# A graph-network kernel: a dense edge-weight matrix for 28 of 98 destination tiles, and 93 of 128 gather groups in the attention stage

**Profile.** One profiled execution on the slowest core, in us unless ns is written; L12 is line 12 of the kernel. 1 busy time (PEld: TensorE's weight loads), 2 busy tenths in 40 slices (PEclk: granted clock), 3 DMA queues, 4 the chain that ended last, 5 costly groups with the idle time before them and its releaser, 6 DMA issues.

```text
span 7535.1 us, 162540 instructions
## 1 busy us (share of the span) xinstructions
PE 5135.2 (68%) x62923; PEld 4645.7 (62%) x62923; DVE 2909.4 (39%) x5206; ACT 1256.8 (17%) x1584; POOL 3567.2 (47%) x3558
## 2 busy tenths in 40 slices
PE   7999999984444444444466346666656666999999
PEld 6999979982222222222255236566656656999999
DVE  7999941121111111111188534444444443211111
ACT  4777730000000000000066100000000000000000
POOL 2111100007777777777775477777777773000000
PEclk9999999996666666666699667777777777999999
DMA  4444438874333333333376124334334444899898
GB/s 144 181 183 183 183 133 272 279 221 114 91 97 93 95 97 91 97 94 94 90 240 194 45 50 107 105 96 113 106 95 113 105 104 121 267 292 288 289 299 271
DMA packets 559751, 1154.83 MB, mean 153 GB/s; under 512 B 155246, under 2 KB 367216, under 8 KB 546464
## 3 DMA queue, kind: packets, MB, share of 16 engines
q1 hardware_dynamic: 234592, 791.28, 32.7%
q10 hardware_dynamic: 215808, 242.43, 9.9%
q0 software_dynamic: 108896, 114.33, 8.0%
HBM read 898.83 MB, written 248.88 MB: 152 GB/s over the span
## 4 chain that ended last, share of the span: by engine, by line
POOL 37%; PE 30%; issue 19%; DVE 8%; ACT 2%; DMA 2%; DVEq 1%; POOLq 0%; SPq 0%; ACTq 0%; PEldq 0%
POOL gath L389 37%; PE banks L916 21%; DVE area L791 2%; PE banks L844 2%; PE banks L1020 2%; DVE gath L792 1%; DMA gath<-tab_l,idx 1%; PE banks L830 1%; DVE area L2026 1%; DVE gath L794 1%; ACT gath L1482 1%; DVE oneh L792 1%; ACT banks L1479 1%; PE banks L1010 1%; PE banks L1557 1%
## 5 line engine op out<-in xcount | busy, mean ns | idle before, releaser
L389 POOL DMA_INDIRECT gath<-tab_l,idx x3328 | 3143.3, 945 | 1724.9 <-issue 1716.1
L1656 PE MATMUL banks<-area,ones 128*128 128x448 f32 (+1 forms) x1040 | 675.2, 822 | 1202.7 <-DVE area L1968 1201.8
L1020 PE MATMUL banks<-oneh,gath 128*64 128x128 f32 x3328 | 682.8, 398 | 840.7 <-DMA gath<-tab_l,idx 800.2
L1656 PEld LDWEIGHTS banks<-area,ones 128*128 128x128 f32 x1040 | 307.7, 311 | 1528.9 <-issue 1528.3
L1020 PEld LDWEIGHTS banks<-oneh,gath 128*64 128x64 f32 x3328 | 645.6, 216 | 863.1 <-DMA gath<-tab_l,idx 822.2
L1968 DVE TENSOR_TENSOR area<-gath,banks 128x448 f32<-128x448 f32 (+1 forms) x256 | 138.9, 584 | 1658.8 <-DMA gath<-tab_l,idx 1646.4
L880 ACT CAST wide<-banks 128x784 uint16<-128x784 f32 x784 | 651.4, 859 | 228.3 <-PE banks L830 228.3
L844 PE MATMUL banks<-feat,wide 128*128 128x129 f16 x9604 | 671.4, 220 | 0.3 <-ACT wide L880 0.3
L844 PEld LDWEIGHTS banks<-feat,wide 128*128 128x128 fp8e4 x9604 | 606.6, 97 | 0.8 <-issue 0.5
L916 PE MATMUL banks<-wide,gath 128*128 128x128 f16 x9604 | 556.6, 220 | 4.9 <-DVE wide L690 2.6
L1093 DVE TENSOR_SCALAR oneh<-banks,group_w 128x128 f32<-128x128 f32 x1664 | 542.5, 405 | 33.6 <-DVE group_w L1089 33.1
(11 more groups left out here) (277 smaller groups left out, 6394.6 us busy)
## 6 DMA issues: line engine op xcount, KB each, us to landing
gath<-counts SPq DMA_DIRECT2D x294, 784.0 KB, 4.6
oneh<-counts SPq DMA_DIRECT2D x294, 784.0 KB, 4.6
counts<-wide SPq DMA_DIRECT2D x98, 1568.0 KB, 5.2
gath<-counts ACTq DMA_DIRECT2D x98, 784.0 KB, 4.8
area<-counts ACTq DMA_DIRECT2D x98, 784.0 KB, 4.9
area<-edge_feat SPq DMA_DIRECT2D x128, 448.0 KB, 4.3
gath<-tab_l,idx POOLq DMA_INDIRECT x3328
edge_h<-area ACTq DMA_DIRECT2D x128, 416.0 KB, 5.1
```

Source lines behind the costliest of these rows:

```text
L389: pool.indirect_dma_start(out=to[:, h, c, 0:H], out_offset=None, in_=table[:, :], in_offset=bass.IndirectOffsetOnAxis(ap=idx[:, slot, c:c ...
L1020: last = T.matmul(window[h][0:H, :], near[:, h, c, :], oneh[:, h, c, :], start=(c == 0), stop=(c == C - 1))
L1656: ins = T.matmul(bank[n][:, 0:(hi - lo) * H], ones[:, :], src[:, lo:hi, :].rearrange("p c f -> p (c f)"), start=first and lo == 0, stop=la ...
```

**Old kernel.**

| what | us |
|---|---|
| median of three executions | 7529.03 |
| lowest, highest | 7525.8, 7532.95 |
| profiled execution, span of its profile | 7535.1 |
| busy: TensorE, GpSimd, VectorE, ScalarE | 5135.2, 3567.2, 2909.4, 1256.8 |

**Reference program.**

```python
def _L1_gnn_ref(...):                        # the edge stage
    msg = _mlp(jnp.concatenate([x[row], edge_attr], axis=1), W1, b1, g1, be1)   # batch norm over edges, SiLU
    sums = jax.ops.segment_sum(msg, col, num_segments=N)
    ...
def _L2_gnn_ref(feat, attention, src, dst, weight, h_bias):   # the attention stage
    h = feat @ weight + h_bias
    m = h[src] * attention
    return jax.ops.segment_sum(m, dst, num_segments=feat.shape[0])
...
x = _layernorm(x + _L0_gnn_ref(...))         # two mean aggregations and an MLP
x = _layernorm(x + _L1_gnn_ref(...))
x = _layernorm(x + _L2_gnn_ref(x, edge_weight1, src, dst, L2_gnn_weight, L2_gnn_h_bias))
x = _layernorm(x + _L3_gnn_ref(...))         # three hops with normalised weights
```

**Change tried.** Beside the edge stage, the entries (sums of attention weights by source and destination) of a dense 98 x 28 tile matrix are now built: for each of 112 steps VectorE compares edge fields with numbers to get one-hot matrices, TensorE multiplies them, ScalarE copies the products from PSUM as a high and a low f16 half, and SyncE stores them. In the attention stage GpSimd gathers groups 0 to 92 only, which hold the destinations of the first 70 tiles; weights of later destinations in them are set to zero. The sums of the last 28 tiles (four blocks) are the stored matrix times an f16 high and low table of the rows, 196 loaded chunks and 5488 matmuls, spread over the first 84 groups. The blocks are taken in another order, each block's first-hop parts over six groups where it was nine, and the input rows of the norm go to DRAM and back, since their SBUF is used for the matrix. The loops of both stages over groups are written out on TensorE, VectorE, ScalarE and SyncE. The attention weights are transposed and their spans gathered ahead of the edge stage. Below is the core of the diff.

```diff
...
+MB, MT0 = 10, 10 * TB
+MT = NT - MT0
+GA = 93
+FIRST_U = 12
+NU = 4 * MT
+KEYS = 4 * NT
+RAWS = MT * BT // P
+CHUNKS = NT // ND_PAIR
+NC = MT * CHUNKS
...
+TURNS = ((0, 12), (1, 21), (10, 27), (2, 33), (3, 39), (11, 45), (4, 51), (5, 57), (12, 63), (6, 69), (7, 75), (8, 84),
+         (13, 88), (9, GA))
+KEPT_BACK = 11
...
+        matrix = nc.dram_tensor("matrix", [MT, CHUNKS, P, 2, 4, ND_PAIR * BT], f16, kind="Internal").ap()
...
+        def parts_at(q):
+
+            out = []
+            for n, (_, at) in enumerate(TURNS[:-1]):
+                room = min(6, TURNS[n + 1][1] - at)
+                first = at + 2
+                room = room if TURNS[n + 1][1] - at >= 6 else 4 if n + 2 < len(TURNS) else 3
+                out += [(n, j) for j in range(NB) if first + j * room // NB == q]
+            return out
+
...
+        def matrix_product(pe, n):
+
+            t, c = divmod(n, CHUNKS)
+            pe.wait_ge(m_in[n % 2], 16 * (n // 2 + 1))
+            if c == 0 and t > 0:
+                pe.wait_ge(m_ev, t)
+            entries = chunk_in[n % 2].rearrange("p (a k s d) -> p a k s d", a=2, k=4, d=BT)
+            for s in range(ND_PAIR):
+                for a in range(2):
+                    last = T.matmul(bank[4][:, 0:P].rearrange("p (k d) -> p k d", d=BT),
+                                    table_m[:, c * ND_PAIR + s, :, :].rearrange("p a f -> p (a f)"), entries[:, a, :, s, :],
+                                    start=(c == s == a == 0), stop=(c == CHUNKS - 1 and s == ND_PAIR - 1 and a == 1))
+            last.then_inc(m_done, 1)
...
+        def steps_dve(dve, n, st):
+            b = TURNS[n][0]
+
+            def sums_and_rows(b, h):
+                sums = bank[1][:, 0:TB * H].rearrange("p (t f) -> p t f", f=H)
+                if b < MB:
+                    return V.tensor_tensor(nod[:, 1, 1, :, :], sums, x2_in, ALU.add)
+                return V.scalar_tensor_tensor(nod[:, 1, 1, :, :], sums, m4[:, 7:8], x2_in, ALU.mult, ALU.add)
...
+            V.tensor_scalar(base_w[:, :], base_i[:, :], MT0 * P, None, ALU.min).then_inc(s_pre, 1)
+            V.tensor_scalar(base_f[:, 0:GA], base_f[:, 0:GA], -1.0, float(MT0 * P), ALU.mult, ALU.add).then_inc(s_pre, 1)
+            dve.wait_ge(s_pre, 9)
+            V.tensor_tensor(near_last, dst_f[:, 0:GA, :],
+                            base_f[:, 0:GA].rearrange("p (g o) -> p g o", o=1).to_broadcast([P, GA, C]), ALU.is_lt)\
+                .then_inc(s_pre, 1)
+            dve.wait_ge(s_pre, 10)
+            V.tensor_tensor(att_s[:, 0:GA, :], att_s[:, 0:GA, :], near_last, ALU.mult).then_inc(s_pre, 1)
+            dve.wait_ge(s_pre, 11)
...
+        def slab_out(sp, u):
+
+            sp.wait_ge(m_lo, 8 * (u + 1))
+            for a in range(2):
+                sp.dma_start(matrix[u // 4, :, :, a, u % 4, :].rearrange("c p e -> p c e"),
+                             slab_m[u % 2][a].rearrange("p (c s) d -> p c (s d)", c=CHUNKS)).then_inc(m_st[u % 2], 16)
...
+        def matrix_in(sp, n):
+
+            sp.dma_start(chunk_in[n % 2], matrix[n // CHUNKS, n % CHUNKS, :, :, :, :].rearrange("p a k e -> p (a k e)"))\
+                .then_inc(m_in[n % 2], 16)
+
+        def chunks_at(q):
+
+            return range(7 * q // 3, 7 * (q + 1) // 3) if q < 3 * MT else range(0)
+
+        def att_pass_sp(sp):
+            for v in range(2):
+                sp.wait_ge(m_st[v], 16 * NU)
+                matrix_in(sp, v)
+            for q in range(GA):
+                if q + RING < GA:
+                    sp.wait_ge(p_att.summed, q + 1 + RING)
+                    sp.dma_start(idx[:, q % RING, :], group(src_idx, q + RING)).then_inc(idx_in[q % RING], 16)
+                for n in chunks_at(q):
+                    if n + 2 < NC:
+                        sp.wait_ge(m_done, n + 1)
+                        matrix_in(sp, n + 2)
...
+                    b = 2 * i + h
+                    sp.wait_ge(d_norm.turn[h], (i + 1) * d_norm.steps + 1)
+                    for table, rows_of, landed in ((tab_l2, nod[:, h, 0, :, :], d_norm.stored[h]),
+                                                   (tab_x2, x2_out[h], x_st[h])):
+                        sp.dma_start(table[b * BN:(b + 1) * BN, :].rearrange("(t p) f -> p t f", p=P), rows_of)\
+                            .then_inc(landed, 16)
...
+        def spans_pool(pool):
+
...
+            for b in range(RAWS):
+                if b >= 2:
+                    pool.wait_ge(m_rs[b % 2], 16 * (b // 2))
+                for q, flat in enumerate((src_flat, dst_flat, att_flat)):
+                    to = stage_m[b % 2][:, q * P:(q + 1) * P]
+                    pool.indirect_dma_start(
+                        out=to if q == 2 else to.bitcast(i32), out_offset=None,
+                        in_=flat.rearrange("p c -> (p c)").rearrange("(o e) -> o e", o=1),
+                        in_offset=bass.IndirectOffsetOnAxis(ap=cell_m[:, b:b + 1], axis=1)).then_inc(m_gat, 16)
...
+        def gather_near(pool, rows_in, first):
+
+            def one(q, h, slot, lists, k):
+                hold(pool, idx_in[slot], lists)
+                hold(pool, p_att.summed, k)
+                for c in range(C):
+                    pool.indirect_dma_start(
+                        out=near[:, h, c, 0:H], out_offset=None, in_=tab_l2[:, :],
+                        in_offset=bass.IndirectOffsetOnAxis(ap=idx[:, slot, c:c + 1], axis=0),
+                    ).then_inc(rows_in[h], 16)
+
+            with pool.Fori(0, GA // RING) as j:
+                for slot in range(RING):
+                    one(None, slot % 2, slot, 16 * (first * (ITERS // 2) + j + 1), RING * j + slot + 3)
+            for q in range(GA // RING * RING, GA):
+                one(q, q % 2, q % RING, 16 * (first * (ITERS // 2) + q // RING + 1), q + 3)
+
         def edges_to_sums_pool(pool, n_win, tables, before, early=False):
...
+            def high_of_entries(act, n):
+
+                act.wait_ge(m_mm, n + 1)
+                j = n % 8
+                S.copy(slab_m[n // 8 % 2][0][:, :, 4 * j:4 * j + 4],
+                       bank[(5, 7)[n % 2]][:, 0:KEYS].rearrange("p (s d) -> p s d", d=D)).then_inc(m_hi, 1)
+
+            def low_of_entries(act, n):
+                act.wait_ge(m_sub, n + 1)
+                j = n % 8
+                S.copy(slab_m[n // 8 % 2][1][:, :, 4 * j:4 * j + 4],
+                       bank[(5, 7)[n % 2]][:, 0:KEYS].rearrange("p (s d) -> p s d", d=D)).then_inc(m_lo, 1)
+
+            def edge_pass_act(act):
+                for q in range(GROUPS):
+                    u = q - FIRST_U - 1
+                    if 0 <= u < NU:
+                        if u >= 2:
+                            act.wait_ge(m_st[u % 2], 32 * (u // 2))
+                        for n in range(8 * u, 8 * u + 8, 2):
+                            for part in (high_of_entries, low_of_entries):
+                                for k in range(2):
+                                    part(act, n + k)
+                    h = q % 2
+                    act.wait_ge(s_eh, q + RING + 1)
+                    act.wait_ge(s_eacc[1], q + 1)
+                    S.activation(emsg[:, h, :, :], ebuf[:, h, :, :], ACT.Square).then_inc(s_esq, 1)
+                    act.dma_start(group(edge_h, q), ebuf[:, h, :, :].rearrange("p c f -> p (c f)")).then_inc(s_est[h], 16)
+                    act.wait_ge(p_msg.onehot, 2 * q + 2)
+                    act.dma_start(group(edge_oh, q), msg_oh[h]).then_inc(s_oh[h], 16)
...
+            def table_high(b, h):
+                if b == 0:
+                    for v in range(2):
+                        act.wait_ge(m_st[v], 16 * NU)
+                return S.activation(table_m[:, b * TB:(b + 1) * TB, 0, :], nod[:, h, 0, :, :], ACT.Identity,
+                                    scale=m4[:, 5:6])
...
+            def entries_of(pe, n):
+
+                v, j, to = n // 8 % 2, n % 8, bank[(5, 7)[n % 2]][:, 0:KEYS]
+                if n >= 2:
+                    pe.wait_ge(m_lo, n - 1)
+                T.matmul(to, low_m[v][0][:, j, :], pair_m[v][:, j, :], start=True, stop=True).then_inc(m_mm, 1)
+
+            def less_high(pe, n):
+
+                v, j, to = n // 8 % 2, n % 8, bank[(5, 7)[n % 2]][:, 0:KEYS]
+                pe.wait_ge(m_hi, n + 1)
+                T.matmul(to, low_m[v][0][:, j, :], pair_m[v][:, j, :], start=True, stop=False)
+                T.matmul(to, low_m[v][1][:, j, :], pair_m[v][:, j, :], start=False, stop=False)
+                T.matmul(to.rearrange("p (s d) -> p s d", d=D), neg_h[:, :], slab_m[n // 8 % 2][0][:, :, 4 * j:4 * j + 4],
+                         start=False, stop=True).then_inc(m_sub, 1)
+
+            def edge_pass_pe(pe, add_up):
+                for _ in edge_products(pe, 0):
+                    pass
+                for q in range(GROUPS):
+                    u = q - FIRST_U - 1
+                    beside = edge_products(pe, q + 1) if q + 1 < GROUPS else iter(())
+                    if 0 <= u < NU:
```

(163 more changed lines are left out.)

498 lines of the change are left out of this document (352 added, 146 removed).

**Predicted.** The prediction took GpSimd's gather issue to pace both stages by groups. Its terms were 7529 - 570 + 40 + 60 + 30 = 7089, say 7090 us, between 6980 and 7270.

**Effect.** Change in run time: -5.6%.

The changed kernel takes 7113.54 us (median of four executions; 7102.95 to 7122.47) against 7530.14 us (also of four), a ratio of 0.944 (95% interval 0.943 to 0.946): 417 us less. The profiled execution spans 7117.0 us, where it was 7535.1.

The account below looks back on a forecast made before the run.

Parts of the forecast that it names:

- 35 x 16.3 = 570 us, all on the path: Attention stage: 35 fewer groups for GpSimd at 16.3 us each save 570 us, if the added work fits beside the gathers.
- 40 us for the hand-over between TensorE and ScalarE: Edge stage: 40 us added for waits, since TensorE and ScalarE hand two PSUM banks back and forth.
- 12.7 forecast: Edge stage, TensorE per group: 6.8 us now plus 5.9 us of new matmuls, together 12.7 of 16.3 us.
- (10.2): Edge stage, VectorE per group: 6,208 new elements, about 7.1 us, beside 3.1 us already there.
- 7.6 for the copies alone: Edge stage, ScalarE per group: 16 PSUM copies of about 0.47 us, 7.6 us.
- The way to a slower kernel: Edge stage: serial TensorE-ScalarE hand-over makes 112 groups take 22 us each, eating 640 us; 7660 us total; chance of slower 0.08.
- The 1.14 ns an element taken for VectorE: Edge stage: rate used for VectorE's new work, putting 6,208 elements a group at about 7.1 us.
- 60 us of waits: Attention stage: 60 us added for new matmuls, matrix loads and waiting beside the remaining gathers.
- TensorE's work of 16.5 us a group: Attention stage: 10.3 us now plus 3.9 for chunks and 2.3 for parts, at clock 0.78; less if it rises.
- The third chunk of a group can wait for its load: Attention stage: a group's third matrix chunk may be held up by its load; given with the 60 us added there.
- The norm was given 30 us: Between the stages: the norm, its extra store and the table's halves add 30 us.

**Why the prediction was close, and where its sum was wrong.**

**The main cause.** The kernel is faster by 417 us because GpSimd, which paces the attention stage by issuing gathers at 16.25 us a group, issues 93 groups where it issued 128. The rest of the destinations come from the new matrix, which TensorE multiplies in chunks of 896 KB loaded beside the parts (784 KB) of the count matrix. With the matrix built but neither loaded nor multiplied, except for one matmul a chunk, the kernel took 6986 us, 544 us less than before: nearly the 569 us that 35 groups take. Using the matrix costs 128 us of that, nearly all as GpSimd's waiting for TensorE.

**"35 x 16.3 = 570 us, all on the path": right.** The first to the last gather lay 2079 us apart and lie 1646 apart; with the new 136 us of waiting taken off, that is the same pace for 93 groups.

**The edge stage was given 40 us for the hand-over between TensorE and ScalarE; it cost nothing.** The last gather of the stage starts at 3754.9 us, where it was 3755.5. The amounts were close: TensorE 790/65 = 12.2 us a group (12.7 forecast), VectorE 10.0 (10.2), ScalarE 538/65 = 8.3 in all, its square of 0.9 us included (7.6 for the copies alone). All lie under 16.3 us, and the two banks in turn cost TensorE 9.5 us of waiting in 300. The way to a slower kernel, four serial rounds of over 4 us between the two engines in each group, did not come. (Its 7660 us left out the norm's 30 us that the sum counts: 7529 - 570 + 640 + 60 + 30 = 7689.)

The 1.14 ns an element taken for VectorE from a comparison against PSUM fitted: 3136 elements took 3413 ns, 1.09 ns each, although both the numbers and the result are 16-bit. The Trainium skill, "VectorE: DVE Perf Modes", section "The perf-mode tier table (the rule you actually need)", has `tensor_tensor` at its slowest mode with any operand in PSUM. The trace agrees. The comparison of 6272 f16 elements in SBUF in the page before takes 3419 ns, half the time an element. The same table of the Trainium skill has `tensor_tensor` at twice that slowest rate for bf16 operands in SBUF.

**The attention stage was given 60 us of waits; it got 136.** This is the term that was mis-sized. The sum set TensorE's work of 16.5 us a group against gathers of 16.3. The work came out shorter: between 4570 and 5720 us, while 63 groups were gathered, TensorE was busy for 947 us, 15.0 us a group, at a clock of 0.92. The groups took 18.2 us each all the same. What was missing is TensorE's waits: 128 us for loads and 37 us for small results of other engines and its own sequencer. Work and these waits are 1112 us, 17.7 us a group, more than the gathers' 16.3; TensorE waited for gathers in 38 us only. The waits for loads come from every third step, which has three chunks and three parts with two buffers for each kind, so that a third load starts only when the first of the step is used up.

The same sum in the same window puts the seven kernels in the order of their times: 18.2 us a group with the third chunk moved to another group (7130 us), 17.7 in the change (7114), 17.4 with the chunks not waited for (7108), 16.7 with half of each chunk multiplied (7077), 16.2 with half of each chunk loaded (7029), 16.0 with the parts not waited for (7012) and 13.2 without chunks (6986). At 16.2 and 16.0, about the pace of the gathers, some 60 us of GpSimd's waiting were still left, so the unevenness of the steps has a share too.

**"The third chunk of a group can wait for its load": seen, but the wrong one of two.** TensorE did wait for the third chunk, 3.3 us on average and up to 4.4. With that wait taken away, while as many chunks were loaded and as many matmuls done, the time was 7108 us, within the spread of the change. With the wait for the third count part taken away in the same manner, zeros multiplied in place of the counts, it was 7012 us.

In the change the chunks do not slow the third part's load. In its 20 waits between 4570 and 5720 us the matrix's queue took 0.0% of the DMA engines' time, and the part landed 5.6 us after its issue on average; without any chunks it was 5.1 us in the waits there. What the chunks do is fill the step ahead of it, with their matmuls and the wait for the third. Halving the bytes of the chunks won 84 us, halving their matmuls 36 us, and the parts without chunks hold GpSimd for 16 us only. So the cost is the sum of work and waits in TensorE's steps: what was taken out of it won time unless it came back as another wait. Moving the third chunk out of the group with three parts won nothing (7130 us); the waits only went from a few long ones to many short ones.

The Trainium skill, "DMA: Bandwidth & Descriptors", section "Issuing engines are not separate DMA queues", says that DMAs started by ScalarE, SyncE and GpSimd run on the same 16 engines and interleave. The traces agree: chunks go by SyncE's queue and parts by ScalarE's, and with the chunks no longer waited for, both moved in the same 6.1 us (37% and 62% of the 16 engines' time). There the third part landed 9.4 us after its issue on average, and the waits for parts rose from 58 to 133 us in the window, so next to nothing was won.

**The norm was given 30 us; it took 12.** Each of the 14 blocks' steps went from 3.6 to 4.1 us, some 6 us in all, and GpSimd's part in the first block came 6 us later. The extra store and the two halves of the table are what was added there; no run takes them away.

The errors went against each other: 40 + 60 + 30 = 130 us were added, 136 + 12 + 4 - 1 = 151 measured, and the forecast of 7090 us fell 23 us short. That the total came so close is in part luck: 40 us not needed in the edge stage and 18 in the norm covered most of the 76 us missing in the attention stage. What stays open: whether a third buffer for the parts, or the parts ahead of the chunks in a step, would win the 100 us; neither was tried.

**What to carry to other kernels.**

Where one engine issues work at a steady pace, as the gathers here, adding work to another is free while that one's work and its waits together stay under the pace. Here TensorE's work alone did, 15.0 us a group against 16.3, but with its waits it was 17.7, and evening out the chunks among the steps won nothing. So count the waits too: compare the loads of the largest step with the buffers of their kind. Here the third of three loads, with two buffers, was waited for by 3 us on average.

A wait in the list is worth what its removal wins. Two waits of 69 and 58 us stood beside each other here; removing the first was worth 6 us, no more than the executions differ by, and removing the second 101. The second was the last one before the result that GpSimd waits for. When loads from two queues share a stage, a wait taken from one may come back at the other, as the 58 us that became 133.

**What the runs showed of the hardware.**

The pace of the indirect DMAs did not change with the load in these stages: 944 ns each (the median before and after) and 0.30 us between them, at a DMA share of 0.36 or 0.77, with VectorE busy for 19% or 61% of the time. In a wait of TensorE of 6 us the DMA engines moved 366 GB/s, above the 283 and 287 that the last hops average. A 784 KB load landed 5.6 us after its issue where no chunk was on its way in the waits for it, and after 9.4 us where chunk loads took 24% of the engines' time in them.

In one step of the changed kernel, after TensorE's waits of 3.2 and 4.0 us the granted clock of the next stretch was 0.50 (1.2 GHz), and the 49 matmuls after the second took 5.41 us instead of 2.90, so a wait can cost more than its length. It did not each time: of the 20 waits for a third part between 4570 and 5720 us, of 2.1 to 4.0 us, 9 were followed by 49 matmuls of 4.2 to 5.4 us and 11 by 49 of 2.9 us.
